# At most three ring items per quad of score tiles, ten points for row maxima in an FFN step, and the low part of wo in four

## The edit

The FFN step gets ten points in place of six: one behind each of the four groups of gate passes, behind three of the four of up, and behind three of the four down products. That puts 90 rows (180 pieces) and five turns ahead of the attention, in place of 54 rows (108 pieces) and three turns. The signals gate_ready and up_ready go up with the last pass of their half. In the attention, a quad held three or four pieces (404 of them, up to quad 115), and a turn came on top of them; now a quad holds three pieces, or two and a turn (332 pieces, up to quad 114, the last turn in quad 115). A turn comes when three pieces of the next block have passed, and the fold of maxima directly behind the block's last piece. Separately, the low part of wo is made in four operations, each behind its own high part.

```diff
@@ -44,12 +44,14 @@
 NX = TPC * HG
 PRE_FROM = 4
 STEPS = NCH * FT
-POINTS = 6
+GATE_POINTS, UP_POINTS, DOWN_POINTS = (0, 1, 2, 3), (4, 5, 6, None), (7, None, 8, 9)
+POINTS = 10
 PRE_ROWS = POINTS * (STEPS - PRE_FROM) // NCH
 VALUES_AT = 3
 COPY_AT = 4
 SLOTS_FROM = 1
-PIECES_TO = 463
+PIECE_SLOTS = ((0, 1, 2), (0, 2, 3))
+TURN_SLOTS, TURN_SLOT = (0, 2), 3
 NORM_TILES = {(0, 0): 355, (0, 1): 363, (0, 2): 371, (0, 3): 379, (1, 0): 411, (1, 1): 451, (1, 2): 484}
 OUT_TILES = {0: 474, 1: 476, 2: 478, 3: 480}
 SHRINK_AT = 492
@@ -89,7 +91,7 @@
     for i, (_, b, qt, h) in enumerate(rows):
         for kc in range(NCH):
             seq.append(("piece", b, qt, (h, kc)))
-            if kc and i == NX * (turned + 1):
+            if kc and i == NX * (turned + 1) + 1:
                 seq.append(("turn", turned, None, None))
                 turned += 1
             ends.append(len(seq))
@@ -113,27 +115,20 @@
     rows = [row for b in range(NB) for row in rows_of(b)][PRE_ROWS:]
     halves = [[("piece", b, qt, (h, kc)) for _, b, qt, h in rows if h // 2 == half for kc in range(NCH)] for half in range(2)]
     left = {b: NCH * sum(row[1] == b for row in rows) for b in range(NB)}
-    total, first = NCH * len(rows), HG * SLOTS_FROM
-    seq, turned, gap, done = [], AHEAD_TURNS, 0, 0
-    at = first
+    seq, turned, gap, quad = [], AHEAD_TURNS, 0, SLOTS_FROM
     while halves[0] or halves[1] or turned < NB:
-        half = 1 if at % HG < 2 else 0
-        ahead = [bool(pieces) and pieces[0][1] < turned + 2 for pieces in halves]
-        due = done * (PIECES_TO - first) < total * (at - first + 1)
-        if ahead[1 - half] and (not ahead[half] or len(halves[1 - half]) > len(halves[half]) + NCH):
-            half = 1 - half
-        if ahead[half] and due:
-            piece = halves[half].pop(0)
-            left[piece[1]] -= 1
-            done += 1
-            gap = gap + 1 if turned < NB and left[turned] == 0 and piece[1] != turned else 0
-            seq.append((at, piece))
-        elif turned < NB and left[turned] == 0:
-            gap += 1
-        if turned < NB and left[turned] == 0 and gap >= 2 and at % HG == HG - 1:
-            seq.append((at, ("turn", turned, None, None)))
+        turn = turned < NB and left[turned] == 0 and (gap >= ITEM_RING or not (halves[0] or halves[1]))
+        for i in TURN_SLOTS if turn else PIECE_SLOTS[quad % 2]:
+            own = [pieces for pieces in (halves[i // 2 == 0], halves[i // 2 == 1]) if pieces and pieces[0][1] < turned + 2]
+            if own:
+                piece = own[0].pop(0)
+                left[piece[1]] -= 1
+                gap = gap + 1 if turned < NB and left[turned] == 0 and piece[1] != turned else 0
+                seq.append((HG * quad + i, piece))
+        if turn:
+            seq.append((HG * quad + TURN_SLOT, ("turn", turned, None, None)))
             turned, gap = turned + 1, 0
-        at += 1
+        quad += 1
     seq += [(tile, ("norm", c, k, None)) for (c, k), tile in NORM_TILES.items() if (c, k) != (1, KC - 2)]
     seq += [(tile, ("out", 0, t, None)) for t, tile in OUT_TILES.items()]
     return sorted(seq, key=lambda item: item[0])
@@ -150,8 +145,10 @@
 
 def point_items(s, i):
 
+    if s < PRE_FROM or i is None:
+        return range(0)
     point = POINTS * (s - PRE_FROM) + i
-    if s < PRE_FROM or point >= len(POINT_ENDS):
+    if point >= len(POINT_ENDS):
         return range(0)
     return range(POINT_ENDS[point - 1] if point else 0, POINT_ENDS[point])
 
@@ -165,7 +162,7 @@
 TURN_AT = {item[1]: j for j, item in enumerate(ITEMS) if item[0] == "turn"}
 FIRST_ROW = {b: min(j for j, item in enumerate(ITEMS) if item[0] in ("row", "piece") and item[1] == b) for b in range(NB)}
 ROWS_BY = {b: max(j for j, item in enumerate(ITEMS) if item[0] in ("row", "piece") and item[1] == b) + 1 for b in range(NB)}
-FOLD_BEFORE = {max(ROWS_BY[b], TURN_AT[b] - 1): b for b in range(NB)}
+FOLD_BEFORE = {ROWS_BY[b]: b for b in range(NB)}
 
 
 NORM_AT = {item[1:3]: j for j, item in enumerate(ALL_ITEMS) if item[0] == "norm"}
@@ -849,8 +846,9 @@
                 pool.wait_ge(y_evac, t + 1)
                 pool.tensor_tensor(acc[:, t, :], acc[:, t, :], bias_o[:, :], ALU.add).then_inc(biased, 1)
 
-            pool.wait_ge(wo_hi_done, KC)
-            low(wo_lo, wo, wo_hi, wo_ready)
+            for k in range(KC):
+                pool.wait_ge(wo_hi_done, k + 1)
+                low(wo_lo[:, k, :], wo[:, k, :], wo_hi[:, k, :], wo_ready)
 
             pool.wait_ge(pv_done, NG * TT)
             for n in range(NG // 2):
@@ -1261,20 +1259,21 @@
 
             for s in range(STEPS):
                 w = width_f(s % FT)
-                for i in range(3):
+                for i in GATE_POINTS + UP_POINTS:
                     point(s, i)
                 dve.wait_ge(silu_done, s + 1)
                 dve.wait_ge(up_ready, s + 1)
                 if s:
                     dve.wait_ge(h_done, s)
                 dve.tensor_tensor(hid[0][0:w, :], sil[0][0:w, :], bank(1)[0:w, :], ALU.mult).then_inc(prod_done, 1)
-                point(s, 3)
+                for i in DOWN_POINTS[:TPC // 2]:
+                    point(s, i)
                 dve.wait_ge(prod_done, s + 1)
                 dve.tensor_copy(h_hi[s % 2][0:w, :], hid[0][0:w, :]).then_inc(h_hi_done, 1)
-                point(s, 4)
+                point(s, DOWN_POINTS[TPC // 2])
                 dve.wait_ge(h_hi_done, s + 1)
                 dve.tensor_tensor(h_lo[s % 2][0:w, :], hid[0][0:w, :], h_hi[s % 2][0:w, :].bitcast(F32), ALU.subtract).then_inc(h_done, 1)
-                point(s, 5)
+                point(s, DOWN_POINTS[TPC - 1])
                 if s == FT:
                     evacuate(0)
             evacuate(1)
@@ -1593,7 +1592,7 @@
                     for t in range(TPC):
                         last = pe.transpose(dst[:, t * P:(t + 1) * P], heads_q[:, t, :], ident[:, :])
                 else:
-                    pe.wait_ge(wo_ready, 1)
+                    pe.wait_ge(wo_ready, KC)
                     pe.wait_ge(xo_ready, KC * (b + 1) - b)
                     if b:
                         pe.wait_ge(item_done, last_of("back", 1) + 1)
@@ -1615,9 +1614,9 @@
                     f0 = (2 * k + g) * P
                     last = passes(bank(g)[0:w, :], gu_hi[u][:, f0:f0 + w], lo[:, f0:f0 + w], x_hi[:, k, cols], x_lo[:, k, cols],
                                   k == 0, k == KC - 1)
-                    if k == KC // 2 - 1:
-                        point(s, 2 * g)
-                return last
+                    if k == KC - 1:
+                        last.then_inc(up_ready if g else gate_ready, 1)
+                    point(s, (UP_POINTS if g else GATE_POINTS)[k])
 
             def down(s, tiles=range(TPC)):
                 c, f = divmod(s, FT)
@@ -1636,18 +1635,14 @@
                 pe.wait_ge(gu_lo_done, s + 1)
                 if s:
                     pe.wait_ge(silu_done, s)
-                half(s, 0).then_inc(gate_ready, 1)
-                point(s, 1)
+                half(s, 0)
                 if s:
                     pe.wait_ge(prod_done, s)
-                half(s, 1).then_inc(up_ready, 1)
-                point(s, 3)
-                if s:
-                    down(s - 1, range(TPC // 2))
-                point(s, 4)
-                if s:
-                    down(s - 1, range(TPC // 2, TPC))
-                point(s, 5)
+                half(s, 1)
+                for t in range(TPC):
+                    if s:
+                        down(s - 1, range(t, t + 1))
+                    point(s, DOWN_POINTS[t])
 
             def scores(at):
                 b, i = divmod(at, PER_BLOCK)
```

## The computation

```python
def _L0_attn_ref(x, Wq, bq, Wk, bk, Wv, bv, Wo, bo):
    Q = (x @ Wq + bq).reshape(B, N, H, d_h)      # H = 32, d_h = 16, N = 1024
    K = x @ Wk + bk
    V = x @ Wv + bv
    attn = jnp.einsum('bnhd,bkd->bhnk', Q, K) * (1.0 / math.sqrt(d_h))
    attn = jax.nn.softmax(attn, axis=-1)
    out = jnp.einsum('bhnk,bkd->bnhd', attn, V).reshape(B, N, D)
    return out @ Wo + bo

def _L0_ffn_ref(x, w_gate_up, w_down):
    gate_up = jnp.einsum('bsh,oh->bso', x, w_gate_up)
    d = gate_up.shape[-1] // 2                   # 1376
    h = jax.nn.silu(gate_up[..., :d]) * gate_up[..., d:]
    return jnp.einsum('bsi,hi->bsh', h, w_down)

xn = _layernorm(x)
x = x + _L0_attn_ref(xn, ...) + _L0_ffn_ref(xn, ...)
xn = _layernorm(x)
x = x + _L1_attn_ref(xn, ...) + _L1_ffn_ref(xn, ...)
```

## The kernel as it stood

| | |
|---|---|
| median of 3 runs | 804.76 us (795.21, 804.76, 848.62) |
| the profiled execution's own time | 793.56 us |
| its span, slowest core | 791.8 us |
| cores' spans | 779.6 to 791.8 us |
| mean granted TensorE clock of that core | 0.951 |
| TensorE busy (matmul) | 720.7 us, 91% |
| VectorE busy | 537.4 us, 68% |
| ScalarE busy | 408.4 us, 52% |
| GpSimd busy | 143.0 us, 18% |
| reductions of pieces (VectorE, L1219) | 512, 684 ns each |
| exponentials (ScalarE, L1046) | 512, 604 ns each |

### One profiled run, no edit

The page is one execution under the profiler, slowest core; times in us unless marked ns, Lnnn a source line. Parts: engine busy times, 40 slices in busy tenths (PEclk is TensorE's granted clock), DMA queues, the critical chain, the costliest instruction groups (busy, mean ns, idle before and its releaser), DMA issues.

```text
span 791.8 us, 11299 instructions; the slowest of 8 cores (779.6 to 791.8 us)
## 1 busy us (share of the span) xinstructions
PE 720.7 (91%) x4168; PEld 415.6 (52%) x4168; DVE 537.4 (68%) x953; ACT 408.4 (52%) x774; POOL 143.0 (18%) x120
## 2 busy tenths in 40 slices
PE   3997999998999997999999999899998989989997
PEld 2776878777888532333333333443334455555454
DVE  5432687787676788888888888888833047864632
ACT  2551222221221586878878878687773443143554
POOL 3252533333335202000000200010001011220000
PEclk9998999999999998999999999999998899975899
DMA  8569655555231240000000000000000043520000
GB/s 226 130 179 204 153 141 131 131 135 140 56 91 41 94 133 1 8 9 9 9 9 8 8 10 9 9 7 3 9 9 0 1 133 92 142 48 8 8 6 34
DMA packets 52186, 50.90 MB, mean 64 GB/s; under 512 B 9684, under 2 KB 36708, under 8 KB 52132
## 3 DMA queue, kind: packets, MB, share of 16 engines
q1 hardware_dynamic: 51860, 49.82, 24.5%
q10 hardware_dynamic: 272, 0.37, 0.1%
HBM read 39.80 MB, written 6.95 MB: 59 GB/s over the span
## 4 chain that ended last, share of the span: by engine, by line
PE 73%; DVE 15%; issue 4%; ACT 2%; SPq 2%; DMA 2%; POOL 0%; DVEq 0%; ACTq 0%
PE ps L1745 14%; DVE buffer L1219 10%; PE ps L1665 9%; PE ps L1458 9%; PE ps L1460 8%; PE ps L1459 8%; PE ps L1579 5%; PE ps L1841 3%; PE ps L1573 3%; PE ps L1805 3%; PE ps L1822 2%; PE ps L1520 1%; PE ps L1693 1%; DMA buffer<-in_wgu 1%; PE ps L1700 1%
## 5 line engine op out<-in xcount | busy, mean ns | idle before, releaser
L1219 DVE TENSOR_REDUCE buffer<-ps 128x1 f32<-128x512 f32 x512 | 326.3, 684 | 75.0 <-PE ps L1579 42.8
L1046 ACT ACTIVATE buffer<-ps 128x512 f32<-128x512 f32 x512 | 267.6, 604 | 102.1 <-PE ps L1665 100.3
L1579 PE MATMUL ps<-buffer 64*128 64x512 f32 x404 | 149.5, 446 | 6.4
L813 POOL TENSOR_TENSOR buffer<-buffer 128x512 fp32r<-128x512 f32 (+5 forms) x57 | 102.0, 1806 | 276.5 <-ACT buffer L924 128.4
L1665 PE MATMUL ps<-buffer 64*128 64x512 f32 x512 | 151.0, 434 | 0.9 <-ACT buffer L1046 0.9
L1665 PEld LDWEIGHTS ps<-buffer 64*128 64x128 f32 x512 | 78.2, 189 | 122.9 <-ACT buffer L1046 90.3
L1458 PE MATMUL ps<-buffer 128*128 128x512 f32 (+2 forms) x336 | 134.7, 401 | 8.0 <-POOL buffer L813 6.2
L1745 PE MATMUL ps<-buffer 128*17 128x512 f32 x1024 | 138.0, 611 | 3.7 <-ACT buffer L1027 3.7
L1459 PE MATMUL ps<-buffer 128*128 128x512 f32 (+2 forms) x336 | 132.4, 394 | 0.0
L1460 PE MATMUL ps<-buffer 128*128 128x512 f32 (+2 forms) x336 | 132.3, 394 | 0.0
L1579 PEld LDWEIGHTS ps<-buffer 64*128 64x128 f32 x404 | 69.1, 186 | 34.9 <-DVE buffer L1219 29.2
(11 more groups left out here) (147 smaller groups left out, 557.7 us busy)
## 6 DMA issues: line engine op xcount, KB each, us to landing
buffer<-in_wgu SPq DMA_DIRECT2D x40, 256.0 KB, 4.3
buffer<-qparts SPq DMA_DIRECT2D x72, 128.0 KB, 4.2
buffer<-in_wdn SPq DMA_DIRECT2D x20, 256.0 KB, 2.7
qparts<-buffer SPq DMA_DIRECT2D x16, 256.0 KB
buffer<-in_x SPq DMA_DIRECT2D x8, 256.0 KB, 5.5
buffer<-buffer SPq DMA_DIRECT2D x59, 32.0 KB, 2.4
buffer<-kparts SPq DMA_DIRECT2D x12, 128.0 KB, 3.9
buffer<-buffer SPq DMA_DIRECT2D x78, 4.0 KB
```

The lines of the kernel that those rows point to most:

```text
L813: pool.tensor_tensor(raw_lo, raw, hi.bitcast(F32), ALU.subtract).then_inc(done, 1)
L1046: act.activation(prob[at % P_RING], bank(score_bank(at)), ACT.Exp, scale=SCALE).then_inc(p_ready, 1)
L1219: dve.tensor_reduce((other if h[1] else maxes)[b % 2][:, u:u + 1], src, AX_X, ALU.max).then_inc(item_done, 1)
L1579: last = pe.matmul(dst, q_slot[n][r:r + HALF, c, h % 2, a * P:(a + 1) * P].bitcast(F32R), k_max[r:r + HALF, kc * CH:(kc + 1) * CH].bitcast ...
```

## A guess before measuring

VectorE's reductions were taken to bound the first attention, TensorE the FFN. FFN cost of 20 us (16.6 plus 3) less attention gain of 35 (35 plus 5 less 5) gave -15 against 797: about 782 us, range 766 to 799.

## On the chip

The kernel now needs 3.8% less time.

The kernel after takes 769.45 us (median of 4 runs, 767.0 to 777.87) against 804.11 us for the kernel before. The ratio is 0.9623, with a 95% interval of 0.9502 to 0.9745: faster, by about 30 us. One of the four runs of the kernel before (848.62 us) was in a slower state of the chip and is left out of the ratio, which compares means of 801.1 and 770.9 us.

What follows compares the result with a forecast made beforehand.

Steps and rivals of the forecast that it cites:

- the largest term: First attention: removing every fourth piece from about 57 of 115 quads, 0.62 us each, saves 35 us.
- The fourth piece costs 0.62 us in each of 57 quads, 35 us: First attention: with three banks, the fourth piece waits for the first one's reduction; removing it saves 57 x 0.62 = 35 us.
- VectorE's reductions set the pace: First attention, about 268 to 606 us: four reductions need 2.6 us a quad, three 1.93, ScalarE alone 2.09.
- The turns give perhaps 5 us: Attention: turns, formerly on top of the pieces, now take the place of one; estimated gain 5 us more.
- The low part of wo in four is off the path, 0: Low part of wo, made in four operations: claimed to be off the path, with an effect of 0.
- Five microseconds were taken off the gain for the copies and for the clock: Attention's 3-item quads, ScalarE at 99%: a lower TensorE clock or each block's copy shows at once; 5 us off.
- The FFN grows by 16.6 us and 3 us of waiting: FFN, bound by TensorE: 72 more pieces at 0.23 us add 16.6 us; steps waiting for VectorE add 3 us.

## Review

### Why the time fell by 30 us, and where the prediction was off

The main cause: in the attention of the kernel before, 60 of the 115 quads (a quad is four score tiles) held a fourth piece of row maxima, in a ring of three PSUM banks. TensorE, which works in order, waited 0.56 us for VectorE's reduction before that piece, and the scores behind it waited too: 2.72 us a quad where three pieces take 2.11. With at most three items the quad runs at ScalarE's pace. Putting fourth pieces back into 45 quads, with all else of the new kernel kept, made quads 1 to 115 take 291.1 us instead of 264.7, and the kernel 797.63 us against 769.45. Its ratio to the kernel before was 0.9979 (0.9918 to 1.004): the gain was gone, though VectorE had the same reductions to do in the attention.

The prediction said 782 us, 15 us faster, in a range of 766 to 799. The measured 769.45 us lies in the range, near its lower end, but the gain was about 30 us, twice the forecast. The direction held, and so did the mechanism of the largest term; one step failed, and other terms were off in size.

1. The fourth piece costs 0.62 us in each of 57 quads, 35 us. The price was right (0.61 us in most), and 60 quads had one. The 53 of them without a turn gave 27.0 us together; the seven under a turn are in the next point. The prediction also said that VectorE's reductions set the pace. Their total did not: VectorE was busy for 44.16 of 50 us before and 43.59 after, while ScalarE's operations in that time rose from 82 to 95. It was the wait for the bank that went.
2. The turns give perhaps 5 us. This was the term most mis-sized: 12 quads with a turn gave 17.8 us. Most of them took 3.27 us with three pieces or 3.87 with four; the quads of the same numbers mostly take 2.11 us now, and a quad with a turn takes about 2.15. With the fold alone moved ahead of the next block's reductions, they gave 7.1 of those 17.8 us; the turn waited for a fold that stood behind work it did not need. The other 10.7 us can be split by an estimate: seven of the quads also lost a fourth piece, at 0.60 us each (3.87 less 3.27) 4.2 us, and turns placed on top of pieces again, in the new kernel with its early fold, cost 6.4 us. Together that is 10.6.
3. The low part of wo in four is off the path, 0. This step failed. One GpSimd subtraction of 4.50 us, from 306.59 us, held a VectorE fold of 16 elements a partition for 4.36 us in place of 0.17, TensorE stood idle for 5.2 us, and its granted clock was 0.50 behind that. With only this part changed, the kernel took 0.9935 of the time before (0.9899 to 0.9971), about 5 us, and the quad with this fold (quad 15) took 4.92 us in place of 8.83. In the whole change that quad gave 6.4 us: it holds no turn any more, and no fold in the attention ran beside a GpSimd operation. The Trainium skill, page "SBUF — State Buffer", section "Who interferes with whom", says that a VectorE instruction with two SBUF inputs contends with a GpSimd instruction that reads SBUF. The fold is such an instruction. The section "SBUF: two separate sides" of the same page of the Trainium skill says that whichever starts first keeps the pair of ports for the whole instruction, and the other is blocked. The trace agrees: the fold began 0.17 us later and ended at 311.12 us, GpSimd's operation at 311.09.
4. Five microseconds were taken off the gain for the copies and for the clock. The copies took most of that: six of the 53 quads with a fourth piece are the second of a block, where the value products wait for ScalarE's copy and a quad takes 2.75 us with three pieces or four, so 6 x 0.61 = 3.7 us were not gained. Elsewhere quads with three pieces kept 2.11 us beside each other (2.11, 2.15, 2.12 in one stretch).
5. The FFN grows by 16.6 us and 3 us of waiting. This held. A piece pushes the next pass back by 0.23 us in both kernels, the steps that carry pieces took 186.4 us in place of 169.5, the first exponential came 18 us later, and TensorE's pieces waited 4.1 us for reductions where they had waited 0.2. With the old FFN and only the fold moved, the same steps took 165.4 us, and with only the wo operations changed 168.3 us, so the price lies between 17 and 21 us.

The sum, from the middle core: FFN and start of the attention +18, quads 1 to 115 -51, the last quads +2, the rest of the kernel +5. That is -26 us; the middle core's span fell by 28 (784.0 to 755.6), and the kernel by about 30. The +5 us of the rest, mostly the second layer, go with the granted clock of single cores. Before the change six of the eight cores took 141.8 to 145.8 us for it, at a mean granted clock of 0.90 to 0.94, and two took 152.1 us at 0.85. After it four took 141.7 to 144.3 us at 0.92 to 0.94, and four 154.6 to 155.6 us at 0.85 or 0.86. So more cores fell into the slow group; nothing here shows that the change made them. With the same 332 pieces placed by the old rule, turns on top of pieces and none in fours, quads 1 to 115 took 271.1 us: fewer and spread pieces, the early fold and the low part of wo in four give 45 us of the 51, and turns in place of a piece the last 6.

### What to carry to other kernels

With a ring of three banks, the fourth item between two points where the in-order engine had other urgent work stalled that engine, although the consumer kept up on average: seven reductions took 4.37 us in two quads (1.89 and 2.48) that lasted 4.84 us. So count items per period, not busy shares, and compare neighbouring periods that hold as many items as the ring has banks and one more. No run here changed the number of banks; whether a longer ring would have done the same is open. Moving 72 items from that loop to a stage bound by TensorE cost 0.23 us each and paid, because a fourth item had cost 0.6 us in the loop. Before calling an operation off the path, look for what another engine ran beside it: a duration far from its group's (4.36 us among 0.17) is such a sign, and a mean over the group hides it.

### What the runs showed of the hardware

A VectorE tensor_tensor of 16 elements a partition, both inputs in SBUF, took 1.13 us and 4.36 us when it started 0.17 us behind GpSimd subtractions of 1.27 and 4.50 us, and 0.17 us in the turns where GpSimd was idle. So the shorter GpSimd operation bounded the delay by its own length without ending the contention. In the kernel after, one fold in the FFN of core 4, at 196.25 us, took 2.02 us beside a GpSimd operation of 2.39 us.

After TensorE's idle stretch of 5.2 us at 306 to 311 us the granted clock was 0.50 from 311 to 315 us, and a score matmul's record there was 0.79 us long where it is 0.50 at full clock. The stall cost more than the fold's delay: the fold took 4.19 us longer than 0.17, and quad 15 took 8.83 us, 5.6 more than other quads with three pieces and a turn (3.27). The slow matmuls behind it are the likely rest (the eight value products took 1.91 us in place of 1.05), though no run separates them from the delay.
